# Dense stage of a graph layer: additions on GpSimd, 1/tot and part of gamma on VectorE from PSUM, a new order of each turn

### What does this kernel compute?

```python
agg = agg / jnp.clip(tot, 1e-08, None)[:, None]
x1 = h + agg
mu = jnp.mean(x1, axis=-1, keepdims=True)
var = jnp.mean(jnp.square(x1 - mu), axis=-1, keepdims=True)
gnn = (x1 - mu) / jnp.sqrt(var + LN_EPS) * gamma + beta
...
x = _layernorm(x + gnn, axis=-1)
```

### What does the change do?

The addition of `xc` goes from VectorE to GpSimd, and the product with 1/tot from GpSimd to VectorE. 1/tot is formed for two tiles at once and lies in PSUM, as does a copy of gamma; VectorE takes five of the 17 rows of the gamma product from there, GpSimd all 17 rows of the product with 1/sd. The two sums of squares of a turn become one reduction over two tiles, the two roots one, the two reciprocals one. VectorE scales five output rows and ScalarE twelve. `p_z` has three buffers, since the fourth bank pair holds gamma and 1/tot. ScalarE takes one root of a spare constant before the stage. Stores go out nine tiles behind the fetches, 13 fetches are written out ahead of SyncE's loop, ten turns are written out ahead of the other engines' loop, and that loop holds 12 turns per pass.

```diff
-TPEEL = 6
+TPEEL = 10
-TRAIL = 7
-OA, OB, OC = 7, 11, 14
-UA = 15
+TRAIL = 9
+FIRST = 13
+OA, OC = 8, 12
+GA = 12
+ZRING = 3
+UNROLL = 12
...
+        p_gam = ps[ZRING][:, 0, 64:64 + H].rearrange("p (j k) -> p j k", j=1)
+        p_rm = ps[ZRING][:, 0, 128:128 + 2 * CJ].rearrange("p (j k) -> p j k", k=1)
+        p_rt = [ps[ZRING][:, n, 0:2 * CJ].rearrange("p (j k) -> p j k", k=1) for n in range(2)]
...
-            first = TRAIL + 2
+            first = FIRST
...
@@ GpSimd
+                if on(1):
+                    k, q = n - 1, (f - 1) % TRING
+                    pool.wait_ge(s_t, k + 1)
+                    nc.gpsimd.tensor_tensor(y_t[q], y_t[q], xc[:, bass.ds(k * CJ, CJ), :], ALU.add).then_inc(s_y, 1)
                 if on(3):
                     k, q = n - 3, (f - 3) % TRING
                     pool.wait_ge(s_u, k + 1)
-                    pool.wait_ge(s_ud, k + 1)
-                    nc.gpsimd.tensor_tensor(y_t[q], y_t[q], gam[:, :, :].broadcast_to([P, CJ, H]), ALU.mult).then_inc(s_v, 1)
+                    nc.gpsimd.tensor_tensor(y_t[q][:, 0:GA, :], y_t[q][:, 0:GA, :], gam[:, :, :].broadcast_to([P, GA, H]),
+                                            ALU.mult).then_inc(s_v, 1)
                 if on(2):
...
+                    pool.wait_ge(s_rs, n - 1)
+                    nc.gpsimd.tensor_tensor(y_t[q], y_t[q], rs[f % 2][:, 0:CJ, :].broadcast_to([P, CJ, H]),
                                             ALU.mult).then_inc(s_u, 1)
-                if on(0):
...
-                    nc.gpsimd.tensor_tensor(y_t[q], agg_t[q][:, :, 0:H], rt[f % 2][:, :, :].broadcast_to([P, CJ, H]),
-                                            ALU.mult).then_inc(s_t, 1)
@@ ScalarE
+            nc.scalar.activation(spare[:, :], eps[:, :], ACT.Sqrt)
...
                 if on(6):
+                    act.wait_ge(s_rs, n - 2)
+                    act.wait_ge(s_out[(f - 6) % TRING], nth(n - 6, f - 6, TRING, 16))
+                    act.wait_ge(s_op, n - 5)
+                    scaled(f - 6, (f - 1) % 2, 0, OA)
+                if on(2) or on(5):
+                    a, b = 0 if on(2) else CJ, 2 * CJ if on(5) else CJ
+                    act.wait_ge(s_ss, n - 1)
...
+                    nc.scalar.activation(sd[:, a:b, :], ss[:, a:b, :], ACT.Sqrt, scale=1.0 / H, bias=eps[:, :]).then_inc(s_sd, 1)
                 if on(6):
+                    scaled(f - 6, (f - 1) % 2, OA, OC).then_inc(s_o, 1)
+                if on(1):
+                    k, q = n - 1, (f - 1) % TRING
+                    act.wait_ge(s_y, k + 1)
+                    nc.scalar.activation(sq[:, 0:CJ, :], y_t[q], ACT.Square).then_inc(s_q1, 1)
                 if on(4):
...
+                        last = nc.scalar.activation(sq[:, CJ + a:CJ + b, :], row_z((f - 4) % ZRING, a, b), ACT.Square)
@@ VectorE
+                if on(0) and f % 2 == 0:
+                    r, h = f % TRING, f // 2 % 2
+                    for i in range(2):
+                        dve.wait_ge(s_agg[r + i], nth(n, f, TRING, 32))
...
+                    V.tensor_scalar(p_rm, agg_all[:, r * CJ:(r + 2) * CJ, H:S], TOT_MIN, None, ALU.max).then_inc(s_rm, 2)
...
+                    V.reciprocal(p_rt[h], p_rm).then_inc(s_rt, 2)
                 if on(4):
...
                     V.reduce_sum(vsum[h][:, :, :], y_t[q], axis=AX_X).then_inc(s_vs, 1)
+                if on(2) or on(5):
...
+                    V.reduce_sum(ss[:, a:b, :], sq[:, a:b, :], axis=AX_X).then_inc(s_ss, 1)
                 if on(0):
...
+                    V.tensor_tensor(y_t[q], agg_t[q][:, :, 0:H],
+                                    p_rt[h][:, i * CJ:(i + 1) * CJ, :].broadcast_to([P, CJ, H]), ALU.mult).then_inc(s_t, 1)
+                if on(2) or on(5):
...
+                    V.reciprocal(rs[f % 2][:, a:b, :], sd[:, a:b, :]).then_inc(s_rs, 1)
+                if on(3):
...
+                    V.tensor_tensor(y_t[q][:, GA:CJ, :], y_t[q][:, GA:CJ, :], p_gam.broadcast_to([P, CJ - GA, H]),
+                                    ALU.mult).then_inc(s_vd, 1)
                 if on(5):
...
+                    V.tensor_tensor(z_t[q][:, OC:CJ, :], row_z((f - 5) % ZRING, OC, CJ),
+                                    rs[f % 2][:, CJ + OC:2 * CJ, :].broadcast_to([P, CJ - OC, H]), ALU.mult).then_inc(s_op, 1)
@@ TensorE
-                pe.wait_ge(s_out[q], nth(k, f - 4, TRING, 16))
+                if f - 4 >= ZRING:
+                    pe.wait_ge(s_o, k - (ZRING - 1))
+                    pe.wait_ge(s_op, k - (ZRING - 1))
```

More of the change, by code:

```diff
@@ L61 @@
 NST = XJ // CJ
-TPEEL = 6
-assert (NST - TPEEL) % TRING == 0
+TPEEL = 10
+assert (NST - TPEEL) % 12 == 0
 ARENA = 14744
@@ L177, in gnn_resnorm @@
         at[0] = 0
-        agg_t = [carve3(CJ, S) for _ in range(TRING)]
+        agg_all = carve3(TRING * CJ, S)
+        agg_t = [agg_all[:, q * CJ:(q + 1) * CJ, :] for q in range(TRING)]
         y_t = [carve3(CJ, H) for _ in range(TRING)]
         z_t = [carve3(CJ, H) for _ in range(TRING)]
-        sq1 = carve3(CJ, H)
-        sq2 = carve3(CJ, H)
+        sq = carve3(2 * CJ, H)
         gam = sb("gam", [P, 1, H], F32)
@@ L187, in gnn_resnorm @@
         eps = sb("eps", [P, 1], F32)
+        spare = sb("spare", [P, 1], F32)
         identf = sb("identf", [P, P], F32)
@@ L191, in gnn_resnorm @@
         bet_k = sb("bet_k", [BK, 1, H], BF16)
[L192 to L197, removed]
+        ss = sb("ss", [P, 2 * CJ, 1], F32)
+        sd = sb("sd", [P, 2 * CJ, 1], F32)
+        rs = [sb(f"rs{n}", [P, 2 * CJ, 1], F32) for n in range(2)]
         bet_part = sb("bet_part", [P, 1, H], BF16)
@@ L257, in gnn_resnorm @@
         s_out = [sem(f"s_out{q}") for q in range(TRING)]
-        s_rm, s_rt, s_t, s_y, s_q1, s_s1, s_d1, s_r1, s_u, s_v, s_vs, s_pv, s_z, s_q2, s_s2, s_d2, s_r2, s_o, s_op, s_ud = (
-            sem(n) for n in ("s_rm", "s_rt", "s_t", "s_y", "s_q1", "s_s1", "s_d1", "s_r1", "s_u", "s_v", "s_vs",
-                             "s_pv", "s_z", "s_q2", "s_s2", "s_d2", "s_r2", "s_o", "s_op", "s_ud"))
+        s_rm, s_rt, s_t, s_y, s_q1, s_q2, s_ss, s_sd, s_rs, s_u, s_v, s_vs, s_pv, s_z, s_o, s_op = (
+            sem(n) for n in ("s_rm", "s_rt", "s_t", "s_y", "s_q1", "s_q2", "s_ss", "s_sd", "s_rs", "s_u", "s_v", "s_vs",
+                             "s_pv", "s_z", "s_o", "s_op"))
+        s_gam, s_vd = sem("s_gam"), sem("s_vd")
         block = ctx.enter_context(nc.Block())
@@ L281, in turns @@
                 body(n, n, lambda lag, n=n: n >= lag)
-            with eng.Fori(0, (NST - TPEEL) // TRING) as i:
-                for k in range(TRING):
-                    body(i * TRING + (TPEEL + k), TPEEL + k, lambda lag: True)
+            with eng.Fori(0, (NST - TPEEL) // UNROLL) as i:
+                for k in range(UNROLL):
+                    body(i * UNROLL + (TPEEL + k), TPEEL + k, lambda lag: True)
             for n in range(NST, NST + LAST):
@@ L456, in turn_t @@
                     pool.wait_ge(s_u, k + 1)
-                    pool.wait_ge(s_ud, k + 1)
-                    nc.gpsimd.tensor_tensor(y_t[q], y_t[q], gam[:, :, :].broadcast_to([P, CJ, H]), ALU.mult).then_inc(s_v, 1)
+                    nc.gpsimd.tensor_tensor(y_t[q][:, 0:GA, :], y_t[q][:, 0:GA, :], gam[:, :, :].broadcast_to([P, GA, H]),
+                                            ALU.mult).then_inc(s_v, 1)
                 if on(2):
-                    k, q, h = n - 2, (f - 2) % TRING, (f - 2) % 2
-                    pool.wait_ge(s_r1, k + 1)
-                    nc.gpsimd.tensor_tensor(y_t[q][:, 0:UA, :], y_t[q][:, 0:UA, :], rs1[h][:, 0:UA, :].broadcast_to([P, UA, H]),
+                    k, q = n - 2, (f - 2) % TRING
+                    pool.wait_ge(s_rs, n - 1)
+                    nc.gpsimd.tensor_tensor(y_t[q], y_t[q], rs[f % 2][:, 0:CJ, :].broadcast_to([P, CJ, H]),
                                             ALU.mult).then_inc(s_u, 1)
-                if on(0):
[L465 to L469, removed]
-                    nc.gpsimd.tensor_tensor(y_t[q], agg_t[q][:, :, 0:H], rt[f % 2][:, :, :].broadcast_to([P, CJ, H]),
-                                            ALU.mult).then_inc(s_t, 1)
             turns(pool, turn_t)
@@ L558, in _, with scaled @@
             evacuate(NCH - 1, NCH - 1)
-            def scaled(k, f, a, b):
+            nc.scalar.activation(spare[:, :], eps[:, :], ACT.Sqrt)
+            def scaled(f, h, a, b):
                 q = f % TRING
                 for j in range(a, b):
-                    last = nc.scalar.activation(z_t[q][:, j, :], row_z(q, j, j + 1)[:, 0, :], ACT.Copy, scale=rs2[q][:, j, :])
+                    last = nc.scalar.activation(z_t[q][:, j, :], row_z(f % ZRING, j, j + 1)[:, 0, :], ACT.Copy,
+                                                scale=rs[h][:, CJ + j, :])
                 return last
@@ L569, in turn_t @@
                 if on(6):
[L570 to L574, removed]
+                    act.wait_ge(s_rs, n - 2)
[5 more added lines that the diff above has]
+                    act.wait_ge(s_ss, n - 1)
```

(85 more changed lines are left out.)

### Where does the old version spend its time?

The page is one execution under the profiler, slowest core; times in us unless marked ns, Lnnn a source line. Parts: engine busy times, 40 slices in busy tenths (PEclk is TensorE's granted clock), DMA queues, the critical chain, the costliest instruction groups (busy, mean ns, idle before and its releaser), DMA issues.

```text
span 925.6 us, 14089 instructions
## 1 busy us (share of the span) xinstructions
PE 647.3 (70%) x3490; PEld 503.0 (54%) x3490; DVE 654.0 (71%) x2214; ACT 498.5 (54%) x1466; POOL 771.2 (83%) x551
## 2 busy tenths in 40 slices
PE   0658755777777667677756848772488888888885
PEld 0547655777676656566756747771244444444442
DVE  5556766666666666665555636670799999999994
ACT  0627544444444444444433424420388888888887
POOL 7778888888888888888888788765899999999992
PEclk9877777666666776765656555665699999999998
DMA  8995544444444444444434434322434444444432
GB/s 268 416 389 126 93 77 77 83 81 83 83 83 82 82 83 82 82 83 82 83 49 82 81 50 83 32 13 28 130 111 146 146 146 153 156 155 156 146 109 108
DMA packets 76091, 106.41 MB, mean 115 GB/s; under 512 B 36978, under 2 KB 55938, under 8 KB 74242
## 3 DMA queue, kind: packets, MB, share of 16 engines
q1 hardware_dynamic: 40416, 94.75, 30.8%
q0 software_dynamic: 34496, 9.96, 14.9%
q10 hardware_dynamic: 1122, 1.04, 0.4%
HBM read 61.92 MB, written 43.79 MB: 114 GB/s over the span
## 4 chain that ended last, share of the span: by engine, by line
POOL 44%; issue 28%; DVE 12%; DMA 12%; ACT 2%; PE 1%; DVEq 0%; POOLq 0%; SPq 0%; ACTq 0%
POOL sums L439 28%; POOL arena L425 15%; DMA sums<-arena 11%; DVE vsum L782 3%; DVE ss L794 3%; DVE arena L825 1%; DVE arena L829 1%; DVE rs L800 1%; ACT arena L565 1%; DVE rs L821 1%; DVE rt L816 1%; PE ps L950 0%; DVE rm L806 0%; DMA arena<-sums 0%; DVE ss L788 0%
## 5 line engine op out<-in xcount | busy, mean ns | idle before, releaser
L439 POOL DMA_INDIRECT sums<-arena x196 | 311.5, 1589 | 69.8 <-issue 58.6
L425 POOL DMA_INDIRECT arena<-in_table,arena x196 | 196.8, 1004 | 59.6 <-issue 52.3
L894 PE MATMUL ps<-arena 128*128 128x196 bf16 x784 | 129.4, 354 | 98.5 <-ACT arena L501 98.2
L907 PEld LDWEIGHTS ps<-arena 128*128 128x128 f32 x980 | 171.1, 265 | 10.8 <-DVE arena L760 2.6
L894 PEld LDWEIGHTS ps<-arena 128*128 128x128 bf16 x784 | 108.0, 143 | 112.8 <-ACT arena L501 105.2
L907 PE MATMUL ps<-arena 128*128 128x49 f32 x980 | 164.8, 341 | 2.5 <-DVE arena L760 2.5
L501 ACT ACTIVATE arena<-arena 128x512 bf16<-128x512 int32 x196 | 129.7, 712 | 24.1 <-DMA arena<-in_attr 12.3
L565 ACT ACTIVATE arena<-ps,rs 128x48 f32<-128x48 f32 x644 | 140.5, 339 | 0.0
L508 ACT ACTIVATE arena<-ps,arena 128x512 bf16<-128x512 f32 x49 | 33.6, 686 | 154.9 <-PE ps L852 154.9
L470 POOL TENSOR_TENSOR arena<-arena,rt 128x816 f32<-128x816 f32 x46 | 105.6, 2295 | 5.8 <-DVE rt L816 5.8
L950 PE MATMUL ps<-vsum,mean_w 128*128 128x480 f32 (+1 forms) x184 | 74.9, 530 | 37.9 <-DVE vsum L782 37.9
(11 more groups left out here) (108 smaller groups left out, 1094.3 us busy)
## 6 DMA issues: line engine op xcount, KB each, us to landing
sums<-xc SPq DMA_DIRECT2D x14, 1372.0 KB, 23.4
out<-arena SPq DMA_DIRECT2D x45, 408.0 KB, 2.6
xc<-in_x SPq DMA_DIRECT2D x44, 408.0 KB, 4.6
arena<-in_src_row SPq DMA_DIRECT2D x49, 256.0 KB, 3.3
arena<-sums SPq DMA_DIRECT2D x45, 220.5 KB, 2.8
arena<-sums SPq DMA_DIRECT2D x45, 196.0 KB, 2.7
arena<-in_attr SPq DMA_DIRECT2D x49, 80.0 KB, 4.0
arena<-in_table,arena POOLq DMA_INDIRECT x196, 4.2
```

Of the source, the lines that this page charges most:

```text
L425: pool.indirect_dma_start(tg[r][:, t, :], None, table, bass.IndirectOffsetOnAxis(ap=cols[:, g:g + 1], axis=0)).then_inc(s_tg[r], 16)
L439: pool.indirect_dma_start(sums, bass.IndirectOffsetOnAxis(ap=idx[r][:, t:t + 1], axis=0), agg[q][:, t, :], None, compute_op=ALU.add).then_ ...
L894: last = mm(p_look[g][:, b * ZW:(b + 1) * ZW], above[f % 2][:, k, t * P:(t + 1) * P], zdiff[:, k, :], start=(k == 0), stop=(k == ZK - 1))
L907: last = mm(p_agg[:, k * S:(k + 1) * S], mk[:, o:o + P], rhs[:, t, :], start=(t == k), stop=(t == C - 1))
```

### How fast was the old version?

| what | value |
|---|---|
| median of 3 runs | 926.18 us (926.0 to 926.69) |
| profiled execution | 927.74 us, its span 925.6 us |
| busy PE / DVE / ACT / POOL | 647.3 / 654.0 / 498.5 / 771.2 us |

### What was predicted before the run?

GpSimd's three operations were taken to fill each 5.6 us turn of the dense stage. At 4.85 us, some 42 turns gain 31 us, less about 1 at the start: 926.2 - 30 = 896 us, between 889 and 908.

### Faster or slower?

New time over old: 0.9698, so faster.

The changed kernel takes 899.38 us (median of 4 runs, 897.11 to 901.18) against 926.43 us for the kernel before (median of 4 runs); the ratio is 0.9698 with a 95% interval of 0.9673 to 0.9723, 27 us faster. The profiled execution took 901.18 us, its span is 899.3 us.

The account below looks back on a forecast made before the run.

Parts of the forecast that it names:

- The turn: Dense stage: GpSimd's three operations plus small handshakes give 4.85 us per turn; some 42 turns gain 0.75 us each, 31 us.
- The step that carried the most: Dense stage: one PSUM operand in VectorE's multiply ends its mutual slowdown with GpSimd, which had inflated 1.56 to 2.314 us.
- The way to the other side: Dense stage: slowdown stays despite PSUM; multiply 1.89, GpSimd's three 5.65 us, kernel about 930 us; chance of slower 0.04.
- The start: Start of the dense stage: the first pair of tiles is waited for together, which costs about 1 us.
- The drain: End of the dense stage: already off GpSimd, so it gains little.

### Why was the prediction right?

The forecast was 896 us, between 889 and 908; measured were 899.4. The main cause of the 27 us is that VectorE and GpSimd no longer shut each other out. Before, VectorE's addition had two operands in SBUF, and so had GpSimd's operations; where the two met, the later one stood still until the earlier one was over, and GpSimd, which the profile shows busy without a break, stood still for about 0.8 us of every turn of 5.60. With that addition left out of the kernel before, GpSimd's product with 1/tot fell from 2.31 to 1.55 us, the turn to 4.84 us and the time from 928.6 to 894.0 us. With 1/tot and gamma of the changed kernel in SBUF again, all else kept, it took 941.4 us, 42 more. The Trainium skill says so in "SBUF — State Buffer", section "Who interferes with whom": a VectorE instruction with two SBUF inputs contends with a GpSimd instruction that reads SBUF, and "it's an exclusive lock". The trace agrees: with both operands in SBUF a product of VectorE that started 0.01 us after one of GpSimd ended 0.87 us after it.

GpSimd's own work hardly changed. With the addition left out, its three operations cost 1.55, 1.91 and 1.48 us in the kernel before, 4.94 in all; in the changed one they cost 4.88: the addition that it took over is dearer than the product that it gave away, and the five rows of gamma that went to VectorE pay for that. With all of gamma on GpSimd half of the gain was gone (913.1 us). What the merged sums and roots, or the new order, are worth by themselves no run shows.

**The turn.** The prediction added GpSimd's three prices, 1.91, 1.35 and 1.56 us, and a little for handshakes to a turn of 4.85 us; they measured 1.92, 1.40 and 1.56. Turns alternate between about 4.96 and 4.80, and 40 of them average 4.95 with five longer ones of 5.17 to 5.61. That GpSimd sets the turn shows in the run with all of gamma on it, whose turns are 5.26 us without a break of GpSimd. In every second turn VectorE forms 1/tot for two tiles, its reciprocal of the deviations comes later, and GpSimd waits some 0.16 us, which makes the 4.96.

**The mechanism.** The step that carried the most was that an operand in PSUM ends the disturbance, and it held: the product on VectorE took 0.99 to 1.01 us in every turn. But the prediction called the disturbance a mutual slowdown; it is a mutual exclusion, first come, first served. The sum came out the same because the waits of the loop were in the durations that it used.

**The way to the other side.** The prediction priced a slowdown that outlives the PSUM operand at 930 us, with 5.65 us for GpSimd's three operations. With those operands in SBUF they came to 5.26 us, yet the kernel took 941.4: GpSimd also waited for VectorE's late reciprocals, 21.3 us in 170. The term covered the one large product, but the five rows of gamma (0.73 instead of 0.35 us) and the clip of the sums (1.22 instead of 0.21 us) stood still too.

**The start, and some luck.** The prediction put 1 us for waiting for two tiles together. From the last scatter to the first product with 1/tot the profile has 10.1 us instead of 6.6, 3.5 more; 3.0 of them lie between the landing of the first tile (650.24) and the start on the pair (653.26). The trace of the kernel before had the size: its second tile came 2.3 us after its first (648.52 and 650.83). The time came within 3.4 us of the forecast because errors offset each other. The 41 turns from the fifth product on gained 26.8 us where 31 were forecast for 42, the start cost 2.5 more than forecast, and the last scatter started 1.4 later; against that the first four turns gained 4.4 us for which the sum had no term. The drain gained nothing (28.4 us in both), near the forecast.

**What it passed over.** The distance of the stores had no word in the prediction, and the change stands on it. With seven tiles instead of nine the changed kernel took 966.7 us, slower than before by 40, because the fetch for VectorE's pair of tiles waited behind a store. In the kernel before, nine tiles change nothing (928.8 against 928.6 us). Nor is the swap a gain by itself: put into the old order of the turn with three output buffers it took 968.9 us, with TensorE and ScalarE waiting for each other and two turns of over 10 us at the jumps of its loop. That the size came out also rests on the change having the longer distance and the new order in it, not on the prediction having found that they were needed.

The last scatter started 1.4 us later in the profile after, and runs of the changed kernel differ by up to 4 us; neither was traced to a cause.

### What carries over to other kernels?

When VectorE and GpSimd both look full, find an operation that ran alone and compare its length: a length in the loop that equals its own plus the rest of the other engine's operation is a wait, and one small operand moved to PSUM can end it. Before an operation takes its inputs in pairs, follow the queue that brings them and see which store stands in front of the fetch. A swap that is worth 0.7 us a turn can cost as much in another place, here where it came with one output buffer less, so test the parts together and apart.

### What did the runs show of the hardware that was not expected?

A one-operand clip of 34 elements per partition waited for GpSimd as the two-operand products did, when both its ends lay in SBUF: 1.22 us, against 0.21 us with its result in PSUM. In the kernel before without the addition the clip of 17 elements did the same: 0.87 us in the mean, against 0.11 to 0.18 at the start of the stage, where GpSimd was idle.

Jumps of a loop show where an engine has no slack. With the loop of 12 turns the turns at its entry and at its two jumps took 5.37, 5.55 and 5.54 us instead of 4.80 to 4.96; in the kernel before, with its loop of four, the turns from the third on lay between 5.59 and 5.61 us. After the two jumps VectorE's first instruction of the turn came after an idle time with nothing to wait for (start, duration, idle before):

```profile
754.62 0.22 DVE L778 TENSOR_SCALAR ps<-arena 128x34 f32<-128x34 f32 x1 [0.34 <-issue]
813.96 0.22 DVE L778 TENSOR_SCALAR ps<-arena 128x34 f32<-128x34 f32 x1 [0.31 <-issue]
```

With all of gamma on GpSimd VectorE stood as long at these places (0.37 and 0.35 us), but no turn was longer than 5.27. A loop of four has it too: in the kernel before without the addition VectorE stood 0.25 to 0.30 us at the jumps. In the kernel with the swap alone ScalarE stood for 4.00 us at such a place, and for 3.74 at the next:

```profile
777.36 1.45 ACT L563 ACTIVATE arena<-ps,rs 128x48 f32<-128x48 f32 x7 [4.00 <-issue]
```

The Trainium skill, "Runtime: NRT & Kernel Launch", section "Instruction fetch mechanics", says that a taken branch whose target lies outside the fetched window makes the engine wait for its instructions. No run here took the loop apart to show that this is the cause.
